# A gated cross-attention and look-up feed-forward block: how the table look-up is computed, and in what order the attention runs

## What was changed

- The look-up is a stair (index times 4/3, rounded by adding and subtracting a large number) plus five clipped ramps. GpSimd makes the stair in two passes. ACT makes each ramp as a Relu into PSUM, DVE clips it from above and adds it (scalar_tensor_tensor). In every second chunk GpSimd makes and adds the first ramp itself, in three more passes. All is scaled by a common unit, which is multiplied back in behind the products. There are 17 chunks of 980 columns (the last has 960): 17 x 5 - 8 = 77 ramps.
- wq, wk, wv and ctx have memory of their own, and there are four index buffers in place of three.
- wk and the first sequence's ctx are loaded first, in four pieces each, and the first keys are computed piece by piece, ahead of hs and q; x comes after the second piece.
- Exp writes its result from PSUM to SBUF; the clip of the probabilities moves from DVE to GpSimd, and so does the normalisation of x (norm).
- Six feed-forward tiles, not five, are done early for sequence 0 alone. ORDER and the three tables of places are new.

```diff
+RAMPS = 5
+LEFT = 2
+ANCHOR = 3 * LEFT
+STAIR = 4.0 / 3.0
+ROUND = 1.5 * 2.0 ** 23
+WIDTH = [980] * 16 + [960]
 START = [sum(WIDTH[:n]) for n in range(len(WIDTH) + 1)]
+CW = max(WIDTH)
 NCH = len(WIDTH)
 LOADS = 1 + -(-(NCH - 1) // 2)
 LUT = 16
-SLOTS = 3
+SLOTS = 4
...
+FIRST = [1 if n % 2 == 0 and n > 0 else 0 for n in range(NCH)]
+STEPS = [(0, k) for k in range(RAMPS)]
+for first in range(1, NCH, 2):
+    STEPS += [(n, k) for k in range(RAMPS) for n in range(first, min(first + 2, NCH)) if k >= FIRST[n]]
+STEP = {step: i for i, step in enumerate(STEPS)}
...
-EARLY = 5
+EARLY = 6
 DOWN = 2
-DOWNS = 5
+DOWNS = 6
 
 ORDER = (
-    "hs0 hs1 q0 q1 q2 q3 k00 k01 r v00 k02 k03 v01 v02 s00 k10 s01 k11 s02 pv00 k12 s03 pv01 k13 s04 v10 s05 "
-    "pv02 v11 v12 pv03 s10 s11 o0 pv10 s12 s13 pv11 s14 s15 pv12 xn0 pv13 f0 o1 f1 f2 f3 f4 d0 d1 xn1 d2 d3 d4").split()
-
...
+    "k00 k01 k02 k03 hs0 hs1 q0 q1 q2 r q3 v00 v01 v02 s00 s01 s02 s03 pv00 pv01 s04 k10 s05 k11 k12 k13 pv02 "
+    "pv03 s10 v10 o0 s11 v11 s12 v12 xn0 pv10 s13 pv11 s14 f0 s15 pv12 pv13 f1 o1 f2 f3 f4 f5 d0 d1 d2 d3 xn1 "
+    "d4 d5").split()
...
+    "ln14": 51, "ln15": 51, "f2": 51, "f3": 51, "f4": 52, "f5": 53, "hid0": 59, "hid1": 60, "hid2": 62, "hid3":
+    64, "hid4": 66, "hid5": 68, "hid6": 71, "hid7": 74, "hid8": 77, "hid9": 78, "hid10": 78}
+POOL_AT = {"load2": 1, "load3": 1, "root": 3, "norm": 3, "consts": 7, "load4": 7, "affine": 11, "load5": 11, "beta0":
+    11, "beta1": 11, "clip00": 11, "clip01": 11, "clip02": 11, "clip03": 14, "clip04": 15, "clip05": 15,
+    "load6": 15, "clip10": 21, "ln00": 23, "ln01": 23, "ln02": 23, "clip11": 23, "load7": 23, "ln03": 24,
...
         def expanded(engine, end):
 
-            engine.wait_ge(picked, PICKS * chunk_of(end))
+            engine.wait_ge(merged, 1 + max(STEP[n, RAMPS - 1] for n in range(chunk_of(end))))
...
             @block.sync
             def _(sp):
                 sp.dma_start(lut[:, 0:LUT], ins["lut"]).then_inc(lut_loaded, 16)
-                sp.dma_start(x[:], ins["x"].rearrange("(b s) h -> s b h", b=B)).then_inc(x_loaded, 16)
-                sp.dma_start(wq, ins["wq"]).then_inc(w_loaded["wq"], 16)
+                for k in range(KT):
+                    sp.dma_start(wk[:, k, :], ins["wk"][:, k, :]).then_inc(wk_loaded[k], 16)
+                    sp.dma_start(ctx[0][:, k, :], ins["ctx"][0, :, k, :]).then_inc(wk_loaded[k], 16)
+                    if k == 1:
+                        sp.dma_start(x[:], ins["x"].rearrange("(b s) h -> s b h", b=B)).then_inc(x_loaded, 16)
+                sp.dma_start(bk[:], ins["bk"]).then_inc(bk_loaded, 16)
+                sp.dma_start(wq[:], ins["wq"]).then_inc(w_loaded["wq"], 16)
                 sp.dma_start(bq[:], ins["bq"]).then_inc(bq_loaded, 16)
-                sp.dma_start(wk, ins["wk"]).then_inc(w_loaded["wk"], 16)
-                sp.dma_start(ctx[0], ins["ctx"][0]).then_inc(ctx_loaded[0], 16)
-                sp.dma_start(bk[:], ins["bk"]).then_inc(bk_loaded, 16)
-                sp.dma_start(bv[:], ins["bv"]).then_inc(bv_loaded, 16)
...
+                def first_keys():
+
+                    to = [begin(f"k0{m}") for m in range(KT)]
+                    for k in range(KT):
+                        pe.wait_ge(wk_loaded[k], 16 * 2)
+                        for m in range(KT):
+                            mm = nc.tensor.matmul(to[m][0:P, 0:T], wk[:, k, tile_of(m)], ctx[0][:, k, :], start=(k == 0),
+                                                  stop=(k == KT - 1))
+                            if k == KT - 1:
+                                mm.then_inc(unit_mm, 1)
...
+                def ramp(n, k):
+
+                    at = STEP[n, k]
+                    need(act, merged, at - 1)
+                    nc.scalar.activation(ramp_ps[at % 2][:, 0:width(n)], chunk_idx(n), ACT.Relu, bias=shift[:, k:k + 1],
+                                         scale=slope[:, k:k + 1]).then_inc(ramp_done, 1)
...
                         for c in range(2):
                             t = (2 * i + c) % TT
-                            nc.scalar.activation(scores_of(name, c), scores_of(name, c), ACT.Exp, scale=SCORE_SCALE,
-                                                 bias=mask_bias[:, t, b:b + 1]).then_inc(exp_done, 1)
+                            ex = nc.scalar.activation(
+                                prob[:, (tile + c) % (PROB_BUFS * TT), :].rearrange("p (a c) -> p a c", a=2),
+                                scores_of(name, c), ACT.Exp, scale=SCORE_SCALE, bias=mask_bias[:, t, b:b + 1])
+                        ex.then_inc(freed_, 1)
...
+                def merge(n, k):
+
+                    if k == FIRST[n]:
+                        dve.wait_ge(base_done, n + 1)
+                    else:
+                        dve.wait_ge(merged, STEP[n, k - 1] + 1)
+                    at = STEP[n, k]
+                    dve.wait_ge(ramp_done, at + 1)
+                    nc.vector.scalar_tensor_tensor(chunk_w(n), ramp_ps[at % 2][:, 0:width(n)], height[:, k:k + 1], chunk_w(n),
+                                                   ALU.min, ALU.subtract if k == LEFT else ALU.add).then_inc(merged, 1)
...
+                                            apply_absolute_value=True).then_inc(step_done, 1)
+                    dve.wait_ge(step_done, 1)
+                    nc.vector.tensor_scalar(unit[:, 2:3], unit[:, 0:1], TINY, 4.0, ALU.max, ALU.mult).then_inc(step_done, 1)
+                    dve.wait_ge(step_done, 2)
+                    nc.vector.reciprocal(unit[:, 1:2], unit[:, 2:3]).then_inc(step_done, 1)
                     dve.wait_ge(step_done, 3)
-                    nc.vector.scalar_tensor_tensor(size[:, 0:2, :], rise[:], -1.0, rise[:], ALU.mult, ALU.max).then_inc(step_done, 1)
-                    nc.vector.tensor_scalar(slope[:], rise[:, 0, :], -1.0, None, ALU.mult).then_inc(step_done, 1)
-                    nc.vector.tensor_tensor(bend[:, 0, :], rise[:, 0, :], rise[:, 1, :], ALU.add).then_inc(step_done, 1)
-                    for half in range(2):
-                        own = slice(half, half + 1)
-                        nc.vector.scalar_tensor_tensor(pair_base[:, own], pair_step[:, own], -6.0 - 2.0 * half,
-                                                       lut[:, 6 + 2 * half:7 + 2 * half], ALU.mult, ALU.add)\
+                    nc.vector.tensor_scalar(level[:], lut[:], unit[:, 1:2], None, ALU.mult).then_inc(step_done, 1)
+                    dve.wait_ge(step_done, 4)
+                    nc.vector.scalar_tensor_tensor(slope[:], level[:, 2:LUT:3], 2.0, level[:, 1:LUT:3], ALU.add,
+                                                   ALU.subtract).then_inc(step_done, 1)
+                    nc.vector.scalar_tensor_tensor(inner[:], level[:, 1:LUT:3], 1.0, level[:, 0:LUT - 1:3], ALU.add,
+                                                   ALU.subtract).then_inc(step_done, 1)
+                    nc.vector.scalar_tensor_tensor(height[:], level[:, 3:LUT:3], 4.0, level[:, 0:LUT - 1:3], ALU.add,
+                                                   ALU.subtract).then_inc(step_done, 1)
+                    dve.wait_ge(step_done, 6)
+                    nc.vector.scalar_tensor_tensor(inner[:, 0:LEFT], level[:, 3:ANCHOR + 1:3], 1.0, level[:, 2:ANCHOR:3],
+                                                   ALU.add, ALU.subtract).then_inc(step_done, 1)
+                    dve.wait_ge(step_done, 8)
+                    for k in range(RAMPS):
+                        own = slice(k, k + 1)
+                        corner = 3.0 * k + 2.0 if k < LEFT else -(3.0 * k + 1.0)
+                        nc.vector.scalar_tensor_tensor(shift[:, own], slope[:, own], corner, inner[:, own], ALU.mult, ALU.add)\
                             .then_inc(step_done, 1)
...
                 def hidden(j):
@@ -832,8 +741,8 @@
                     dve.wait_ge(silu_done, j + 1)
                     need(dve, down_mm, B * (j - 1))
                     own = slice(first_of(j) * S, ROWS)
-                    nc.vector.tensor_tensor(hid[j % 2][0:w, own], silu[j % 2][0:w, own], bank[1][0:w, own],
-                                            ALU.mult).then_inc(hid_done, 1)
+                    nc.vector.scalar_tensor_tensor(hid[j % 2][0:w, own], bank[1][0:w, own], unit[0:w, 2:3], silu[j % 2][0:w, own],
+                                                   ALU.mult, ALU.mult).then_inc(hid_done, 1)
...
+                def stair(n):
+                    nc.gpsimd.tensor_scalar(chunk_w(n), chunk_idx(n), STAIR, ROUND, ALU.mult, ALU.add).then_inc(stair_done, 1)
+
+                def base(n):
+                    pool.wait_ge(stair_done, n + 1)
+                    nc.gpsimd.tensor_scalar(chunk_w(n), chunk_w(n), ROUND + STAIR * ANCHOR, level[:, ANCHOR:ANCHOR + 1],
+                                            ALU.subtract, ALU.subtract).then_inc(left_done if FIRST[n] else base_done, 1)
+                    if FIRST[n]:
+                        before = LEFT_STEPS * sum(FIRST[:n])
```

(109 more changed lines are left out.)

206 lines of the change are left out of this document (44 added, 162 removed), and 18 rows, old and new, of tables (ACT_AT, DVE_AT, POOL_AT).

## The program it belongs to

```python
# x: (16, 112, 512) float32; ctx_2048: (16, 375, 512); 16 heads of 32
q, k, v = proj(hs, Wq, bq, S), proj(at, Wk, bk, T), proj(at, Wv, bv, T)
scores = jnp.clip(jnp.einsum('bhsd,bhtd->bhst', q, k) / scale, -50.0, 50.0)
probs = jax.nn.softmax(jnp.where(attend, scores, -50.0), axis=-1)
ctx = jnp.einsum('bhst,bhtd->bhsd', probs, v).transpose(0, 2, 1, 3).reshape(B, S, H)
delta = ctx @ Wo.T + bo
x = x + tanh(g_xattn) * layernorm(rs * delta)

# the feed-forward weights are indices into a table of 16 floats
gate = xn @ lut[gate_idx].T        # xn = layernorm(x); gate_idx: (1376, 512)
up = xn @ lut[up_idx].T            # up_idx: (1376, 512)
h = jax.nn.silu(gate) * up
x = x + tanh(g_ffn) * (h @ lut[down_idx].T)   # down_idx: (512, 1376)
```

## The kernel as it stood

| | before |
|---|---|
| time, median of 3 runs | 177.62 us (177.6 to 177.69) |
| span of the profiled execution, slowest core | 175.1 us |
| PE busy | 149.5 us (85%) |
| ACT busy | 147.9 us (84%) |
| DVE busy | 144.8 us (83%) |
| POOL busy | 138.4 us (79%) |
| ACT: bent lines (L571), masks (L578, L581) | 74.9 + 37.1 + 18.5 = 130.5 us |
| DVE: picks (L753, L766) | 81.4 + 21.8 = 103.2 us |
| POOL: lines (L907, two groups) | 79.8 + 39.6 = 119.4 us |
| PE gate/up product, 224 columns (L537) | 80 records, 16.3 us busy |
| PE gate/up product, 112 columns (L537, L507) | 160 records, 19.5 us busy |

### One profiled run, no edit

How to read it: one execution, slowest core, us unless ns; L and a number is a source line. 1 busy time by engine, 2 the same in 40 slices (tenths; PEclk the granted TensorE clock), 3 DMA queues, 4 the chain that set the end, 5 groups by cost and what they waited for, 6 DMA issues and landing times.

```text
span 175.1 us, 2697 instructions; the slowest of 8 cores (170.4 to 175.1 us)
## 1 busy us (share of the span) xinstructions
PE 149.5 (85%) x968; PEld 99.7 (57%) x968; DVE 144.8 (83%) x147; ACT 147.9 (84%) x186; POOL 138.4 (79%) x154
## 2 busy tenths in 40 slices
PE   0048999999999999977985669999979999999891
PEld 0037976554566646443344458489467887788450
DVE  4867597959599999999469999879998888979942
ACT  3279999999999999999923898968899999999920
POOL 6299998989998838988538378568999999899810
PEclk9999999999999999997599756999999999999998
DMA  4999998950033000600006000007000600100003
GB/s 95 251 199 309 244 272 278 260 119 13 2 51 69 4 0 4 120 0 0 0 4 120 0 4 0 0 4 120 0 0 0 95 0 0 17 0 0 4 0 105
DMA packets 5393, 12.09 MB, mean 69 GB/s; under 512 B 2627, under 2 KB 2883, under 8 KB 4868
## 3 DMA queue, kind: packets, MB, share of 16 engines
q0 software_dynamic: 1440, 4.26, 14.8%
q1 hardware_dynamic: 3940, 7.65, 14.5%
HBM read 15.25 MB, written 0.46 MB: 90 GB/s over the span
## 4 chain that ended last, share of the span: by engine, by line
PE 44%; ACT 22%; DVE 21%; issue 8%; POOL 1%; DMA 1%; DVEq 0%; POOLq 0%
PE bank_pair L410 23%; ACT ring L571 11%; DVE expanded_to L753 8%; ACT mask_ps L578 6%; PE bank_pair L496 6%; PE bank_pair L482 4%; PE bank_pair L465 3%; ACT mask_ps L581 3%; PE bank_pair L552 2%; DVE inv_den L773 2%; PE bank_pair L416 2%; PE bank_pair L491 2%; DVE prob L688 1%; PE bank_pair L507 1%; ACT q_t L629 1%
## 5 line engine op out<-in xcount | busy, mean ns | idle before, releaser
L907 POOL TENSOR_SCALAR ring<-ring,slope,height 128x1024 f32<-128x1024 f32 (+2 forms) x72 | 79.8, 1114 | 14.5 <-ACT ring L571 14.3
L753 DVE COPY_PREDICATED expanded_to<-mask_ps,ring 128x2048 f32<-128x2048 int32 (+2 forms) x36 | 81.4, 2260 | 11.1 <-POOL ring L907 5.7
L571 ACT ACTIVATE ring<-idx,corner 128x1024 f32<-128x1024 uint16 (+2 forms) x72 | 74.9, 1060 | 5.6 <-DMA idx<-in_idx 5.6
L410 PE MATMUL bank_pair<-expanded_to 128*128 128x375 f32 (+1 forms) x112 | 42.7, 532 | 0.0
L907 POOL TENSOR_SCALAR expanded_to<-idx,pair_step,pair_base 128x1024 f32<-128x1024 uint16 (+2 forms) x36 | 39.6, 1108 | 0.4
L578 ACT ACTIVATE mask_ps<-idx,minus 128x1024 int32<-128x1024 uint16 (+2 forms) x36 | 37.1, 1030 | 1.0 <-DVE expanded_to L753 0.9
L537 PEld LDWEIGHTS bank_pair<-hs_t,expanded_to 128*128 128x128 f32 (+1 forms) x176 | 27.2, 188 | 8.3 <-issue 4.9
L537 PE MATMUL bank_pair<-hs_t,expanded_to 128*128 128x112 f32 (+2 forms) x176 | 29.7, 319 | 1.9 <-DVE q_t L835 1.1
L410 PEld LDWEIGHTS bank_pair<-expanded_to 128*128 128x128 f32 (+1 forms) x112 | 20.6, 188 | 18.3 <-issue 11.2
L766 DVE COPY_PREDICATED expanded_to<-mask_ps,expanded_to 128x1024 f32<-128x1024 int32 (+2 forms) x18 | 21.8, 1211 | 0.9 <-ACT mask_ps L581 0.2
L581 ACT ACTIVATE mask_ps<-idx,minus 128x1024 int32<-128x1024 uint16 (+2 forms) x18 | 18.5, 1030 | 2.3 <-DVE expanded_to L753 2.1
(11 more groups left out here) (89 smaller groups left out, 132.9 us busy)
## 6 DMA issues: line engine op xcount, KB each, us to landing
idx<-in_idx POOLq DMA_DIRECT2D x7, 512.0 KB, 5.5
expanded_to<-in_ctx SPq DMA_DIRECT2D x2, 750.0 KB, 19.8
expanded_to<-in_wq SPq DMA_DIRECT2D x1, 1024.0 KB, 10.4
expanded_to<-in_wk SPq DMA_DIRECT2D x1, 1024.0 KB, 14.9
expanded_to<-in_wv SPq DMA_DIRECT2D x1, 1024.0 KB, 21.5
wo<-in_wo SPq DMA_DIRECT2D x1, 1024.0 KB, 14.8
x<-in_x SPq DMA_DIRECT2D x1, 448.0 KB, 5.0
q_blk<-q_t SPq DMA_DIRECT2D x8, 56.0 KB, 8.5
```

The source lines that it names most:

```text
L410: mm = nc.tensor.matmul(to[0:rows, 0:cols], left(k), right(k), start=(k == 0), stop=(k == KT - 1))
L571: nc.scalar.activation(leaf_to(n, leaf), chunk_idx(n), ACT.Abs, bias=corner[:, COLUMN[leaf]:COLUMN[leaf] + 1]).then_inc(fold_done, 1)
L753: nc.vector.copy_predicated(both_halves(n), choice.unsqueeze(1).broadcast_to([P, 2, width(n)]), both_leaves(n, ("low_mid", "low_out")[leve ...
L907: nc.gpsimd.tensor_scalar(leaf_to(n, leaf), from_, times, plus, ALU.mult, ALU.add).then_inc(leaf_done, 1)
```

## Expected

The prediction took PE's own stream, 149.5 us, as the floor, with ACT and DVE just under it. Its terms, 177.6 - 4 - 8 - 1 + 0.6 = 165.2, gave a forecast of 165.5 us, between 158.5 and 172.5.

## On the chip

Change in run time: +49.9%.

The changed kernel took 267.26 us, median of 4 runs (264.37 to 268.4), and the kernel before 177.61 us beside it: over the fast runs a ratio of 1.499 with a 95% interval from 1.492 to 1.507. The forecast was 165.5 us.

A forecast was written before the change was run, and what follows sets the result against it.

The forecast's parts named there:

- POOL sheds 119.4 us and takes up some 90. None of the three stays near PE.: GpSimd's work in the look-up: old passes leave, new ones come; ACT, DVE and GpSimd all end clear of PE's time.
- The way to the other side: Clips wait on GpSimd about 5 us, PE stalls 2 us at eight groups, clock stays low: about 180 us; slower 0.06.
- the passes: In the look-up, one ramp on ScalarE takes 1.07 us and one merge on VectorE about 1.27 us, 77 of each.
- ScalarE's sum: ScalarE's busy time over the whole kernel falls from 147.9 to about 100 us.
- The relief in the middle: From 60 to 140 us, PE's idle time and low clock improve with ACT and DVE relieved: 8 us gained.
- 1 us at the end: At the last tile, the wait for its weights gives 1 us.
- less 0.6: One more tile done in halves costs 0.6 us, by the products of 112 and 224 columns.
- I count 4 of those 6 us: At the start, PE begins on the keys' first piece at about 5 us instead of 11.3; 4 us counted as gain.

## Review

### Why the prediction was wrong

**The main cause.** The change gave GpSimd 39 large passes whose pair of operations is slow on that engine: subtract-subtract and max-min took 3.5 to 3.6 us for 980 columns, and subtract-multiply 3.5 us, where multiply-then-add takes 1.01 us. These passes (the second stair pass, the clip of the first ramp, the clip of the probabilities, the normalisation) took 131.5 us, GpSimd's busy time became 195.0 us, and it had 70% of the chain of waits. With only these passes rewritten as multiply-then-add on the same tiles, which gives other values, they took 38.2 us, GpSimd's busy time fell to 101.4 us, core 4 went from 265.1 to 174.5 us, and the kernel from 267.3 to 197.6 us. (Core 4 is one of those that were not held; two or four cores were held at a granted clock of 0.81 to 0.83 in each execution of that kernel, and needed some 20 us more.) The reverse holds as well: the kernel before, with 36 of its multiply-add passes turned into subtract-multiply, took 242.2 us in place of 177.9. And a kernel that computes everything, with only multiply-add passes on GpSimd and the clips on VectorE, took 206.6 us.

**The step that failed: "POOL sheds 119.4 us and takes up some 90. None of the three stays near PE."** This is the count of GpSimd's work: its old passes go, the new ones come. The 90 us were given without their terms; they fit a price near 1.1 us for each wide pass, the price of the multiply-add pass of before, for with the 39 passes as multiply-add GpSimd took up 101.4 - 138.4 + 119.4 = 82 us. As built it took up 195.0 - 138.4 + 119.4 = 176 us. The kernel before had no wide GpSimd pass with a subtraction, a maximum or a minimum, so no row bore this price, and the step should have been marked as the uncertain one.

**The way to the other side was named, with the wrong size.** The prediction said that the clip would wait in GpSimd's order behind passes of a chunk, that PE would stall and its clock stay low, and gave 180 us: 2 us at each of eight groups, behind blocks of passes of about 5 us. The mechanism is what happened: PE waited up to 16.5 us for one clip, and its clock was 0.58 from 60 to 80 us and 0.62 from 160 to 180 us, around its two longest waits for clips. The small steps of the layer normalisation, which were on GpSimd before too, waited in the same way: they held VectorE for 19.3 us and through it PE for 19.1 us, its longest wait. What was mis-sized are the passes in the blocks, 3.2 to 3.6 us each.

**ScalarE and VectorE: the passes about right, ScalarE's sum too low.** A ramp took 1.17 us (forecast 1.07), a merge 1.23 (forecast 1.27). In the kernel with cheap GpSimd passes VectorE was busy 122 us (forecast near 120) and ScalarE 116 us (forecast about 100), 67% of its span.

**The relief in the middle, "8 us", and 1 us at the end, less 0.6: about right, and seen only with GpSimd's passes made cheap.** From the first scores to the end of core 4, the kernel before needed 174.5 - 44.15 = 130.4 us and the one with multiply-add passes 174.5 - 50.9 = 123.6 us: 6.8 us less, against 8.4 forecast. The three terms were not measured apart.

**The start, "I count 4 of those 6 us": wrong in sign.** The prediction let PE start on the first piece of the keys at about 5 us, which no row showed, in place of 11.3, and counted 4 us of that. In the changed kernel PE began at 7.9 to 11.0 us. But the same first units (keys, transposes, q, v), which the kernel before has done at 43.2 to 45.0 us, were done only at 50.9 to 53.8 us on the cores that were not held in the kernel with cheap passes. On core 4, with cheap passes, this is 50.9 in place of 44.15 us, a loss of 6.75 us that eats the 6.8 us from the middle. PE waited there 16.9 us for the pieces of the first context, 11.5 of them before its first product, and x landed near 23 us instead of under 7 us. With wk, the context and x loaded whole, PE began at 18.5 us and the first units were still done about 2 us earlier. With x and q first again, PE started at 9.8 us and had the first units done at 49.7 us, with one wait of 4.4 us for the context and a clock of 0.83 in that stretch. An earlier first product was worth nothing here: what the traces point to is when the last input of the stage lands (24.25 us on core 4) and how much work stands behind it (26.7 us up to the first scores).

**What was left of the gain.** With GpSimd's passes at the price that was forecast, the cores that were not held would have been level with the kernel before (core 4 174.5 against 174.5 us; medians over the cores of the profiled executions 175.6 against 174.4), not 12 us faster. The kernel as a whole was 20 us slower even so, 197.6 against 177.9 us, since in every execution two or four cores ran at a clock of 0.81 to 0.83. The prediction had no term for that. In the 14 executions of the kernel before that were measured beside the experiments, one had such cores (0.90, 181.8 us).

**Open.** Why cores are held in these kernels and hardly in the kernel before, which of the early loads holds the context up, where the last 17 us of the complete kernel go, and whether a clip on GpSimd can be built cheaply, was not tried.

### What to carry to other kernels

Price a GpSimd pass by its pair of operations, not by its width: take the duration from a row with the same pair, and where no row has it, measure it before 39 passes rest on it. When two busy engines are relieved onto a third, bound the third one's sum at the worst price that its operations could have, since a wait in its order reaches every engine behind it. A pass that moves back brings its cost along: with the clips on VectorE again the kernel stayed 29.6 us above the one before. For a start that is filled with transfers, compare the time at which the whole first stage is done, not that of the first product, and on more than one core: one core alone showed no gain from the whole loads, six showed 2 us.

### What the runs showed of the hardware

- GpSimd, 980 columns of float32, two scalar operands: 1.01 us for multiply-add, add-multiply and multiply-multiply (1.08 with a column operand), 3.47 to 3.57 us for every other pair that was tried, add-add among them. One operation alone, 2.65 to 2.67 us, is slower than multiply-add; so a lone add is better written as multiply by 1.0, then add (1.01 us on these tiles), and a lone multiply as multiply, then add 0.0. An addition of two tensors of the same width took 2.25 us.
- These durations hardly move with the neighbours: the 17 subtract-subtract passes of the changed kernel lie between 3491 and 3581 ns. One at 11.1 us had VectorE idle beside it and took 3.57 us; two at 33.9 us, with VectorE busy 2.9 of 7.1 us, took 7.11 us together.
- Held clocks came in pairs of cores (0 and 1, 2 and 3, and so on), not by die. In the profiled execution with multiply-then-add passes, cores 2 and 3 had 0.78 to 0.81 in every window of 20 us from 40 to 160 us, and a product of 224 columns took 400 ns; cores 0 and 1 of the same die had a mean of 0.96 and 0.98, and the same product took 349 ns.
